# One decoder layer on eight cores: another layout for the two attention parts, with row and column groups of TensorE and a residual kept in PSUM

## What was changed

The stage of the experts keeps its arithmetic. What stands ahead of it is written anew:

- x is normalized by VectorE and turned by TensorE; the turned copy of x from memory (128 KB) is no longer loaded. The context is loaded twice: turned, in two halves on rows 0 to 63 and 64 to 127, and as rows of keys (`crows`, 13 tiles of 64 columns).
- The eight heads lie in eight banks. The scores use 32 rows each and are issued in an order that goes through the four row groups first. VectorE takes the maxima of heads 0 and 1 of that order alone, then in pairs. The product with the values writes 32 rows of one bank for each pair of heads, in place of 128.
- Cross-attention: the scores are two products at a time, each on 64 rows (`step`), issued once with the bias of the query ahead of the query, and once with the query. The minimum of the negated scores is taken in place by VectorE (`lowest`), running over 1024 keys first (the early group), which is rescaled once, and then over the rest. The weighted sum is taken over the raw context (64 columns, two column halves), and multiplied by Wv afterwards; `vx` and its 13 products are gone.
- The residual stays in a PSUM bank (`x1_bank`), to which products are added; a turned copy (`x1cT`, `x2cT_bank`) is kept in the same way.
- Products of zeros: 48 at the start and 4 between turns, in place of 10, 13, 2, 2 and 20.

```diff
-
-RUNS = [(0, 4), (4, 8), (8, 11), (11, KT)]
-EARLY = 2
...
+V = 1 + C
+W = V + 1
...
+STEPS = [((0, 256, 0, 0), (256, 512, 0, 1)),
+         ((512, 768, 256, 2), (768, 1024, 256, 3)),
+         ((1024, 1408, 512, 4), (1408, NK, 512, 5))]
+HALF = [[(lo, hi) for lo, hi, _, _ in parts] for parts in zip(*STEPS)]
+CT_COLS = max(sum(hi - lo for lo, hi in half) for half in HALF)
...
+FILL_LOAD = 48
+FILL_TURNS = 4
...
+            rstd_of(0)
+            rstd_of(1)
+            rstd_of(2)
+            pool.wait_ge(rstd_ready, 3)
+            pool.wait_ge(raw_ready, 1)
+            g.tensor_scalar(minus_bk[:], qx_raw[:, P:P + 1], rstd[:, 2:3], w2n[:, P + 2:P + 3],
+                            ALU.mult, ALU.add).then_inc(bk_ready, 1)
+            rstd_of(3)
...
+            mm(bank(7)[:, 0:C], xnT[:, 0:P], qf("wv"), start=True, stop=True)
+            pe.wait_ge(other_ready, 1)
+            mm(bank(5)[:, 0:P], wkg[:], xnT[:, P:T], start=True, stop=True).then_inc(k_filled, 1)
+            mm(bank(7)[:, C:2 * C], xnT[:, P:T], qf("wv"), start=True, stop=True).then_inc(v_filled, 1)
...
+            def score_head(n):
+                h = ORDER[n]
+                rows = slice(2 * D * (h // 2), 2 * D * (h // 2 + 1))
+                mm(score(h), q[rows, h % 2, :], k[rows, :], start=False, stop=True).then_inc(score_filled, 1)
...
+            pe.wait_ge(q_ready, 1)
+            pe.wait_ge(k_ready, 2)
+            for n in range(GROUPS):
+                score_head(n)
+            pe.wait_ge(q_ready, 2)
+            for b in (4, 5, 6):
+                mask(b)
+            pe.wait_ge(v_ready, 1)
+            mask(7)
+            for n in range(GROUPS, H):
...
-            sum_pair(2)
-
+            def sum_heads(ns, ready):
...
+                pe.wait_ge(probsT_ready[ready], 1)
+                for t in range(2):
+                    for n in ns:
+                        h = ORDER[n]
+                        rows = slice(2 * D * (h // 2), 2 * D * (h // 2 + 1))
+                        values = v[:, t, h // 2].rearrange("p b d -> p (b d)")[:, h % 2 * D:h % 2 * D + 2 * D]
+                        last = mm(heads_bank[rows, :], values, probsT[:, n, t * P:(t + 1) * P],
+                                  start=(h % 2 == 0 and t == 0), stop=(h % 2 == 1 and t == 1))
+                return last
...
+            pe.wait_ge(cross_loaded, 16)
+            pe.wait_ge(centre_ready, 1)
+            mm(wout_bank, cf("woutT"), centre[:], start=True, stop=True).then_inc(wout_filled, 1)
+            mm(w2_bank[:, 0:P + 1], cf("wqT"), cross_in[:, c_at["wkT2"].start:c_at["bk"].stop], start=True, stop=True)
+            mm(w2_bank[:, P + 1:P + 2], cf("wkT2"), cf("bq"), start=True, stop=True)
+            mm(w2_bank[:, P + 2:P + 3], cf("bq").to_broadcast([P, P]), cf("bk"), start=True, stop=True
+               ).then_inc(w2_filled, 1)
+            turn_head(2)
+            turn_head(3)
+            turn_head(4)
+            fill(FILL_TURNS, 4)
+            turn_head(5)
+            sum_heads((0, 1), 0)
+            turn_head(6)
+            pe.wait_ge(x0_ready, 1)
+            mm(x1cT_bank, x0[:, 1:V], ident[:], start=True, stop=False)
...
             pe.wait_ge(rden_ready, 1)
             tr(rden_bank, rden_wide[:], ident[:]).then_inc(rden_turned, 1)
...
-            def context_values(runs):
-                for j in (j for run in runs for j in range(*run)):
-                    group = next(n for n, (a, b) in enumerate(VALUES) if a <= j < b)
-                    m, at = tile_rows(j), (j - VALUES[group][0]) * V
-                    last = mm(vx_bank[group][0:m, at:at + V], cT[0:KD + 1, j * P:j * P + m], wv[:],
-                              start=True, stop=True)
...
+            sum_heads((6,), 3)
+            sum_heads((4, 5), 2)
...
+            mm(x1cT_bank, wout[:, 1:V], oT[:], start=False, stop=True).then_inc(x1cT_filled, 1)
+            mm(x1_bank, oT[:], wout[:], start=False, stop=True).then_inc(x1_filled, 1)
...
+            def step(s, query, first, signal=None):
+                for half, (lo, hi, at, b) in enumerate(STEPS[s]):
+                    rows = slice(half * KD, (half + 1) * KD)
+                    last = mm(bank(b)[:, 0:hi - lo], query[rows], cT[rows, at:at + hi - lo],
+                              start=first, stop=not first)
+                if signal is not None:
+                    last.then_inc(signal, 1)
...
+            pe.wait_ge(cT_loaded, 16)
             pe.wait_ge(w2_ready, 1)
...
+            minus_bq = w2n[:, P + 1:P + 2].to_broadcast([P, P])
+            step(0, minus_bq, True)
+            pe.wait_ge(x1cT_ready, 1)
+            mm(raw_bank[:, 0:P], w2n[:, 0:P], x1cT[:], start=True, stop=True)
+            mm(raw_bank[:, P:P + 1], x1cT[:], w2n[:, P:P + 1], start=True, stop=True).then_inc(qx_filled, 1)
+            step(1, minus_bq, True)
+            step(2, minus_bq, True)
+            pe.wait_ge(raw_ready, 1)
+            pe.wait_ge(rstd_ready, 3)
+            tr(rstd_bank, rstd[:, 2:3].to_broadcast([P, P]), ident[:]).then_inc(rstd_turned, 1)
             pe.wait_ge(qx_ready, 1)
...
+            for s in range(len(STEPS)):
+                step(s, qx, False, cscore_filled)
...
+            def sum_run(n, dst, first, last):
...
+                pe.wait_ge(cprobsT_ready[n], 1)
+                for j in range(*TURNS[n]):
+                    m, rows = tile_rows(j), slice(j % 2 * KD, (j % 2 + 1) * KD)
+                    product = mm(dst[rows, :], crows[0:m, j, :], cprobsT[0:m, j, :],
+                                 start=(j in first), stop=(j in last))
+                return product
...
+            pe.wait_ge(crows_loaded, 16)
+            pe.wait_ge(cprobs_ready, 1)
             turn_run(0)
...
+            pe.wait_ge(cprobs_ready, 2)
             turn_run(1)
...
+            pe.wait_ge(wv_ready, 1)
+            pe.wait_ge(rescale_ready, 1)
+            tr(rescale_bank, rescale[:].to_broadcast([P, P]), ident[:]).then_inc(rescale_turned, 1)
+            pe.wait_ge(cprobs_ready, 3)
             turn_run(2)
+            sum_run(0, early_bank, (0, 1), ())
+            pe.wait_ge(cprobs_ready, 4)
             turn_run(3)
...
+            sum_run(1, early_bank, (), (6, 7)).then_inc(early_filled, 1)
...
+            mm(x2cT_bank, ident[:], x1cT[:], start=True, stop=False)
+            pe.wait_ge(ones_ready, 1)
+            mm(x2cT_bank, bv[:, 1:V], ones[:], start=False, stop=False)
+            mm(x1_bank, ones[:], bv[:], start=False, stop=False, skip_group_check=True)
+            pe.wait_ge(rescaleT_ready, 1)
+            pe.wait_ge(crden_ready, 1)
+            tr(crden_bank, crden[:].to_broadcast([P, P]), ident[:]).then_inc(crden_turned, 1)
+            pe.wait_ge(early_scaled, 1)
+            mm(mixed_bank, ident[:], early[:], start=True, stop=False)
+            sum_run(2, mixed_bank, (), ())
+            sum_run(3, mixed_bank, (), (KT - 2, KT - 1)).then_inc(mixed_filled, 1)
...
+            pe.wait_ge(mixed_ready, 1)
+            mm(x2cT_bank, wv2[:, 1:V], mixed[:], start=False, stop=True).then_inc(x2cT_filled, 1)
+            mm(x1_bank, mixed[:], wv2[:], start=False, stop=True, skip_group_check=True).then_inc(x2_filled, 1)
...
+            def copy(dst, src, scale=1.0):
+                return a.activation(dst, src, ACT.Copy, scale=scale)
...
+            def sum_squares(n, ready):
...
+                a.activation(squares[:], x1_bank[:, 1:W], ACT.Square, accum_out=var_eps[:, n:n + 1]
                              ).then_inc(var_ready, 1)
...
             for t in range(2):
...
+                dve.wait_ge(rstd_ready, t + 1)
+                d.tensor_scalar(xn[:, t, :], halves[t], mean_var[:, t, 0:1], rstd[:, t:t + 1],
+                                ALU.subtract, ALU.mult).then_inc(xn_ready, 1)
+            dve.wait_ge(xn_turned, 2)
+            d.tensor_copy(xnT[:, P:T], bank(5)[:, 0:P]).then_inc(other_ready, 1)
...
+            def max_head(n):
+                h = ORDER[n]
+                dve.wait_ge(score_filled, n + 1)
+                d.tensor_reduce(nmax[:, h:h + 1], score(h), X, ALU.max, negate=True).then_inc(max_ready, 1)
...
+            def max_pair(n):
+                h = ORDER[n]
+                dve.wait_ge(score_filled, n + 2)
+                d.tensor_reduce(nmax[:, h:h + 3:2], banks(n, T), X, ALU.max, negate=True).then_inc(max_ready, 2)
...
+            max_head(0)
+            max_head(1)
+            max_pair(2)
+            max_pair(4)
+            max_pair(6)
+            keep_heads(0, slice(0, 2), 2)
+            keep_heads(1, slice(2, 4), 4)
+            keep_heads(3, slice(6, 7), 7)
...
-            d.tensor_tensor(x1[:, 0:V], x1_bank, x0[:], ALU.add).then_inc(x1_ready, 1)
...
+            dve.wait_ge(x1cT_filled, 1)
+            d.tensor_copy(x1cT[:], x1cT_bank).then_inc(x1cT_ready, 1)
             dve.wait_ge(raw_ready, 1)
+            dve.wait_ge(rstd_turned, 1)
+            d.tensor_tensor(qx[:], qx_raw[:, 0:P], rstd_bank, ALU.mult).then_inc(qx_ready, 1)
...
```

(93 more changed lines are left out.)

585 lines of the change are left out of this document (220 added, 365 removed).

## The program it belongs to

```python
def ln(x):  # no gain, no offset, eps 1e-5
    return (x - mean(x)) / sqrt(var(x) + eps)

# x (4, 256, 128), ctx (4, 1601, 64), all float32
x = x + attention(ln(x), w_qkv, w_out, head_scales)   # 8 heads of 16, causal;
      # scores = q k^T / 4 + head_scales[h] * (q[:3] . dirs[h]) (k[:3] . dirs[h])
q = ln(x) @ Wq + bq                                    # (256, 128)
k = ctx @ Wk + bk                                      # (1601, 128)
v = ctx @ Wv + bv
x = x + softmax(q @ k^T) @ v                           # one head, no scale, 1601 keys
xf = ln(x)                                             # 8 experts of 512 and a shared one
w = top 2 of sigmoid(xf @ gate_w + bias), made to sum to 1
out = 0.1 * (shared(xf) + sum_e w_e * down_e(gelu(up_e(xf))))
x = x + out / (max|out| over a row + 1e-6)
```

## The kernel as it stood

| | |
|---|---|
| time, median of 3 runs | 53.04 us (52.75 to 53.65) |
| span of the profiled execution, first to last instruction | 50.8 us (the eight cores: 49.9 to 51.0) |
| mean granted TensorE clock, by core | 0.989 to 1.000; 9 tenths or more in each of the 40 slices |
| busy: PE, DVE, ACT, POOL | 90%, 56%, 52%, 14% of the span |
| chain that ended last | PE 88%, DVE 6%, issue 1% |
| DMA | 6.85 MB; busy in slices 2 to 20 of 40, idle after |
| gelu of the experts (L670) | 8.9 us, 375 ns each |
| products of up (L536) | 64 records, 8.4 us, 276 ns each |

### One profiled run, no edit

One profiled execution on the slowest core, in us unless ns is written; L12 is line 12 of the kernel. 1 busy time (PEld: TensorE's weight loads), 2 busy tenths in 40 slices (PEclk: granted clock), 3 DMA queues, 4 the chain that ended last, 5 costly groups with the idle time before them and its releaser, 6 DMA issues.

```text
span 50.8 us, 1035 instructions; the slowest of 8 cores (49.9 to 51.0 us)
## 1 busy us (share of the span) xinstructions
PE 45.6 (90%) x368; PEld 41.2 (81%) x368; DVE 28.2 (56%) x95; ACT 26.2 (52%) x85; POOL 7.2 (14%) x19
## 2 busy tenths in 40 slices
PE   2999999999999999999999948999999999999500
PEld 2999987776999999964799918999999999999400
DVE  0937325495859934408996642606899445327440
ACT  0910054089652427664996930399956844862000
POOL 4702980000000003100000003092000000000000
PEclk9999999999999999999999999999999999999999
DMA  0496999999999999999400000000000000000001
GB/s 0 124 261 143 206 245 217 312 387 358 319 358 342 339 310 368 319 329 232 142 4 19 0 0 0 0 6 0 0 0 0 0 0 0 0 0 0 0 0 52
DMA packets 1668, 6.85 MB, mean 135 GB/s; under 512 B 320, under 2 KB 960, under 8 KB 1280
## 3 DMA queue, kind: packets, MB, share of 16 engines
q1 hardware_dynamic: 1520, 6.60, 43.4%
q10 hardware_dynamic: 144, 0.20, 1.2%
HBM read 6.73 MB, written 0.07 MB: 134 GB/s over the span
## 4 chain that ended last, share of the span: by engine, by line
PE 88%; DVE 6%; issue 1%; DVEq 0%
PE scores L536 16%; PE prod L338 8%; PE scores L419 7%; PE scores L480 5%; PE turn L551 5%; PE total L551 5%; PE prod L551 5%; PE scores L399 5%; PE scores L445 4%; PE scores L502 4%; PE scores L345 3%; PE turn L410 3%; PE total L502 2%; PE turn L490 2%; PE total L445 1%
## 5 line engine op out<-in xcount | busy, mean ns | idle before, releaser
L670 ACT ACTIVATE hid<-scores,ffn_in 128x128 f32<-128x128 f32 x32 | 8.9, 375 | 3.1 <-PE scores L536 3.1
L536 PE MATMUL scores<-x3T,expert_in 128*128 128x128 f32 x64 | 8.4, 276 | 0.0
L536 PEld LDWEIGHTS scores<-x3T,expert_in 128*128 128x128 f32 x64 | 7.7, 192 | 0.0
L338 PE MATMUL prod<-zeros 128*128 128x128 bf16 x47 | 5.0, 273 | 1.0 <-DVE zeros L684 1.0
L338 PEld LDWEIGHTS prod<-zeros 128*128 128x128 bf16 x47 | 4.2, 127 | 1.6 <-DVE zeros L684 1.0
L299 POOL TENSOR_TENSOR rstd<-var_eps,minus_half 128x1 f32<-128x1 f32 (+1 forms) x3 | 1.8, 605 | 24.2 <-ACT squares L579 22.1
L600 ACT ACTIVATE probs<-scores,nmax 128x256 f32<-128x256 f32 x8 | 3.7, 475 | 1.8 <-DVE nmax L721 1.8
L419 PE MATMUL scores<-probsT,v 128*128 128x128 f32 x32 | 4.2, 275 | 0.0
L419 PEld LDWEIGHTS scores<-probsT,v 128*128 128x128 f32 x32 | 3.9, 192 | 0.0
L721 DVE TENSOR_REDUCE nmax<-scores 128x2 f32<-128x512 f32 x4 | 2.6, 687 | 1.6 <-PE scores L399 1.6
L551 PE MATMUL total<-expert_in,hid 128*128 128x128 f32 x24 | 3.2, 275 | 0.0
(11 more groups left out here) (171 smaller groups left out, 84.1 us busy)
## 6 DMA issues: line engine op xcount, KB each, us to landing
expert_in<-expert_w SPq DMA_DIRECT2D x3, 1536.0 KB, 15.2
down_b_in<-down_b SPq DMA_DIRECT2D x1, 576.0 KB, 20.7
cT<-ctxT SPq DMA_DIRECT2D x1, 400.2 KB, 7.7
cross_in<-cross_pack SPq DMA_DIRECT2D x1, 384.0 KB, 6.4
key_in<-key_pack ACTq DMA_DIRECT2D x1, 192.5 KB, 3.0
qv_in<-qv_pack SPq DMA_DIRECT2D x1, 129.0 KB, 5.1
x_in<-x_pack SPq DMA_DIRECT2D x1, 128.5 KB, 2.8
xT_in<-xT SPq DMA_DIRECT2D x1, 128.0 KB, 3.0
```

Of the source, the lines that this page charges most:

```text
L338: mm(prod[:, 0:P], zeros[:], zeros[:], start=True, stop=True)
L536: last = mm(scores[:, at:at + P], up_in(e, i), x3T[:] if e else x3cT[:], start=True, stop=True)
L670: a.activation(hid[:, e % 4, i, :], scores[:, at:at + P] if e else pre[:, i, :], ACT.Gelu, bias=ff("up_b")[:, e * IT + i:e * IT + i + 1]). ...
```

## On the chip

The kernel now needs 3.8% more time.

The changed kernel took 55.11 us (median of 5 runs, 54.55 to 56.56) against 53.65 us of the kernel before on the same chip (52.75 to 53.89). The ratio is 1.038 with a 95% interval of 1.029 to 1.048, so it is about 2 us slower, where 3.6 us less had been forecast. The ratio leaves out the slower runs of both kernels, among them the two of 56.56 us, in which some cores show a lower granted clock, so it doesn't follow from the two medians. The profiled execution took 54.65 us, with a span of 52.8 us on its slowest core, core 0. The span before was 51.0 us on core 6.

What follows compares the result with a forecast made beforehand. Ahead of the experts TensorE was taken as the bound (chain 88% PE). Savings of 3.2 and 0.6 us sum to 3.8; less 0.2 for waits between engines, 53.04 becomes 49.4 us, range 48.2 to 51.6.

Steps and rivals of the forecast that it cites:

- The second term: Cross-attention: shorter scores and fewer products after the last exp, with some added steps, take 0.6 us off in all.
- The heads: Stage up to oT: overlapping scores and paired products of 32 rows bring oT at about 15.4 us, 3.2 us sooner.
- The entry: Ahead of the first scores: x is normalized at about the same time, so the scores' start stays at 8.7 us.
- From oT to the query: Squares, the power on GpSimd and the turn stay in the chain; 3.4 us remain about as they are.
- Scores to the last exp: Cross-attention: scores take about 1.6 us in place of 2.85, minima as long as the maxima; little gained.
- The tail: Cross-attention after the last exp: half the old products' time (27.5 to 29.7), plus rescaling, turn, multiplication and Wv product.
- The forecast rival: TensorE's clock halves in cross-attention waits, first experts at 1.2 GHz: adds 3 to 4 us, about 53; no separate chance.

## Review

### Why the prediction was wrong

The forecast took 3.2 us off for the heads and 0.6 us off for the cross-attention. The second term is the step that failed most: from the last step of the heads (oT) to the second `up` of the experts the rewritten cross-attention takes 3.17 us more than the old one, not 0.6 us less. This is the main cause of the loss. The heads became 2.14 us shorter and the entry 0.67 us longer.

What makes the cross-attention longer is, for the larger part, its order on the in-order queues and the form of its minima. With four edits in it the kernel took 53.03 us against 55.11 us and was level with the kernel before (ratio to it 1.0015, 0.997 to 1.006, in place of 1.038, each on one chip). VectorE adds the bias of the query, which had been products; the two products with Wv and its bias go ahead of the scores; the minima are plain reductions; and VectorE adds the turned residual and the value bias, which had been products too. So 2 us of the loss lie in the order and form of that stage. About 1 us more is left in it, and is told at the end of this section.

**The heads.** I had forecast 3.2 us less at oT. The part up to the exps was right: the scores of four heads on four row groups overlap, eight records take 0.71 us where two heads in one group took 1.13 us for four, and the first exp comes 1.16 us after the first score. From the end of the exps to oT I had counted on products of 32 output rows taking half the time, and on nothing else in the way. The first half held, and by more than forecast. Eight records of two heads took 0.63 us in place of 1.06 us, and the sixteen of the last four heads, side by side in four groups of columns, took 0.67 us where two groups of eight had taken 1.06 us each. What failed is the second half, that nothing else is in the way. Other work stood between them: a turned residual of 0.22 us ahead of the last head's turn, and the copy of head seven's turned probabilities, for which VectorE's queue made the reciprocal wait. The stretch shrank by 0.84 us and not by 2. This was read from the timelines; no run took the heads apart. The kernel before, core 6:

```profile
17.10 0.97 PEld L419 LDWEIGHTS scores<-probsT,v 128*128 128x128 f32 x8
...
17.21 1.06 PE L419 MATMUL scores<-probsT,v 128*128 128x128 f32 x8
```

The Trainium skill, "TensorE: Matmul & The Clock Gate", section "The mechanism", says that a weight load overlaps products in flight only when it goes to other rows of the array, or to the background weight buffer. These rows show the overlap on the same 128 rows: the eight loads run from 17.10 to 18.07 us and their eight products from 17.21 to 18.27 us. So other rows were not a condition here.

**The entry.** I had left the start of the scores where it was, at 8.7 us. That failed, too. On the slowest core it came at 9.34 us, though x had arrived a microsecond sooner than there before. Two things stand in the timeline there. The normalization now stands ahead of the turn, so that even the quickest core needs 4.57 us from the statistics to the scores, where six of the eight before needed 3.83 to 3.89 us. And 48 products of zeros took between 4.15 us and 5.30 us on the eight cores. The timeline of the changed kernel's core 0:

```profile
5.19 0.35 DVE L670 TENSOR_SCALAR xn<-x_in,mean_var,rstd 128x128 f32<-128x128 f32 x1 [0.44 <-POOL rstd L272]
...
6.07 0.82 PE L327 MATMUL even<-masks,identb 128*128 128x256 bf16 x4
```

The masks wait until 6.07 us behind the zeros, with the normalized x ready at 5.54. On core 5 the zeros were done at 5.1 us. From the start of one to the start of the next the zeros took 0.107 us on core 0 and 0.056 us in the heads, while the granted clock reads 1.00 in both stretches; by the pace, the first were at the lower of the two levels. The Trainium skill, the same page, section "Wait — 56ns, not 53.3ns?", gives 106.7 ns and 55.6 ns from one product of 128 columns to the next at the two levels, which the trace agrees with. With 32 zeros in place of 48 the kernel took 54.49 us (ratio 1.026, 1.013 to 1.038), inside the uncertainty of the changed one; what the entry costs the kernel stays open.

**From oT to the query.** I had said that 3.4 us remain "about as they are". They did not. The old kernel filled this stretch with products cut to fit into each wait; the new one puts the query bias through TensorE in three steps of 1.9 us together, and the last two stand between the query's own products and the turn of 1/std. On core 0 the power on GpSimd ended at 19.07 us and the copy that frees the bank at 19.52, but the turn started at 20.41. It takes 0.57 us more than before. With the bias added by VectorE the stretch took 3.44 us in place of 4.26 (from the start of oT; 3.69 in the kernel before).

**Scores to the last exp.** I had taken minima and maxima for equal. They are not: 512 values take 0.76 us, 0.14 us for the accumulator's read and a wait for the chain, from 22.04 to 22.89, where a plain maximum takes 0.69 us. But with plain reductions alone nothing was won, since another wait ended later: the first exp stood in ScalarE's queue behind two copies whose products TensorE did last. The exp came 2.88 us after the first score in both forms, 2.62 us with the copies moved ahead and the query bias on VectorE, and 2.27 with the copies moved and the minima plain. To the last exp only 0.5 us are lost, as the new kernel's exps follow each other without gaps.

**The tail.** This was the part of the cross-attention with the largest error: I forecast half of the old time for the products, and that the added steps would cost little. (I counted 19 records in the old tail; the trace has 18, which changes nothing.) From the last exp to the last product it took 4.08 us in place of 2.68. TensorE is busy there nearly throughout, so each record counts: the turned residual and bias (six records, 1.06 us), the turn of the reciprocal, and the early group's product stand one after another, ahead of the last sums. With the residual and bias added by VectorE, 3.43 us were left; there VectorE's rescaling of the early group holds the next product.

**What remained.** After the four edits the stage is still about 1.1 us longer than before (oT to the second `up` 15.07 us, before 13.94 us). More by 0.74 us is the tail, by 0.48 us the way from the first score product to the first exp, by 0.10 us the copy of x3cT, and by 0.58 us the stretch with the sum of squares; less by 0.25 us is the way to the scores, and by 0.53 us the exps. The sum of squares now waits for the second product with Wv, done behind the first (it starts 0.23 us after the copy of x3cT; before 0.39 us ahead of it). What remained was read from the traces, and no run took it apart.

**The forecast rival.** I had given the fall of TensorE's clock as the strongest way to no gain. In the profiled execution of the changed kernel it did not happen: the mean clock is 1.00 on seven cores and 0.995 on the eighth, and the loss is there all the same. In two of its five runs it did, on two and on six cores (means of 0.936 to 0.948, spans up to 54.8 us); both took 56.56 us, and no trace shows in which stage. It also happened when I thinned TensorE's work out: in the one run with only the bias products gone, two of eight cores fell to 0.50 between 20 and 24 us and ended 1.9 to 2.8 us behind the others. Over all runs, a core had a mean clock under 0.98 in 11 of 27 of the changed kernel and its variants, and in 1 of the 20 of the kernel before that were taken beside the variants. Why the new layout meets it more often was not tested.

### What to carry to other kernels

When a stage is rewritten, count what stands in each in-order queue ahead of the one instruction that the chain waits for; here small products and copies that "fill a wait" cost more than the smaller products gave. A change of one wait gives nothing if a second one ends later: look for the wait that ends last, then for the one behind it. Products that write few rows overlapped here as well as forecast, and the stretch still shrank by less than half of the forecast, since waits and other work stood between them; add up the path, and not the products alone.

### What the runs showed of the hardware

- The granted clock of single cores fell to 0.50 after stretches in which TensorE was busy 0.83 us of 2 (32 zeros, core 3), 0.90 and 1.18 us of 2 (bias on VectorE, cores 3 and 7) and 1.38 us of 2 (products with Wv moved ahead as well, core 1); other cores with the same program and nearly the same busy time did not fall (core 0 with the bias on VectorE: busy 0.83 us of 2 from 18 to 20 us, clock 1.00 throughout).
- The same 48 products of zeros took 4.15 to 5.30 us on the eight cores of one execution, with a granted clock of 1.00 in all windows: their pace went from 0.107 to 0.056 us at different times, and on core 0 not at all.
- A row's minimum through an accumulator is two instructions, 0.76 and 0.14 us for 512 values, against 0.69 us for the plain reduction.
- Products of 128 rows, 32 output rows and 128 columns, side by side in two groups of columns, took 0.63 us for eight records; in four groups, 0.67 us for sixteen. Eight with 128 output rows took 1.06 us.
